# Who issues the upper two blocks of the stack of k: eight transfers a turn, from GpSimd's queue or from ScalarE's

## The chip, the cores and the metric

The kernel runs on one core of one Trainium2 chip. The metric is the device time of one execution in microseconds (us), lower is better. Times of single instructions below are from one execution that was recorded by the hardware profiler.

## The reference

One layer of a language model over 2 x 1024 tokens with a width of 512, in float32. A token's row is looked up, and a low-rank term is added to it (the name of a function is followed by what it computes):

```python
h = weight[x] + 2.0 * lora_A[x] @ lora_B
h = h + attn(layernorm(h), W_qkv, W_out)      # 16 heads of 32, causal softmax, T = 1024
h = h + ffn(layernorm(h), w_gate, w_up, w_down, up_reorder_index, down_reorder_index)
# attn: q, k, v = split(x @ W_qkv.T); softmax(mask(q @ k.T / sqrt(32))) @ v; @ W_out.T
# ffn:  rows of activations and weights rounded to fp8 with a scale per row,
#       t = silu(gate) * up, rounded again, then the down projection
```

## The kernel before, in words

The program has two parts. `attend` (from line 117) looks up the tokens, prepares the weights and does the attention; `feed` (from line 1160) does the output projection and the feed-forward layer, one tile of 128 tokens after the other. The change lies in `attend`.

**Turns.** The 16 heads are worked in 4 groups of 4 heads (4 x 32 = 128 partitions), for each of 2 sequences: 8 turns, `TURNS`, i = 0 to 7. While turn i attends (scores, exponentials, values), the engines also prepare turn i + 1: they project k, q and v for it, stack them, and find the maxima of its scores. A turn has 12 steps (`STEPS`: one block of 128 keys against up to 512 queries), and each step has 4 slots. `ORDER` is a table that says which pieces of preparation stand in which slot: in front of the first slot stand `k` half 0, the two `m` pieces and `k` half 1; `q` half 0 stands in slot 0 and `q` half 1 in slot 1 (`Q_SLOTS`); the first half of `v` stands in slot 6, and the first of the 48 pieces `s` (scores for the maxima) in slot 19. Every engine walks through the same table in the function `turns` (line 451): in each slot it does first its part of the attention, then the pieces of preparation. Within a slot nothing overtakes: an engine's instructions run in the order of the program.

**One piece `k` or `q`** is a product of 12 matmuls of 512 columns in one of three PSUM banks `work` (line 714). ScalarE copies the bank to `qk`, rounded to a shorter float (the eviction, line 886), and VectorE writes what the rounding lost beside it (line 1083) and frees the bank.

**The stacks.** The scores' product needs, for each head, three blocks of 32 partitions above each other: for q the rounded half, the rest, and the rounded half again, for k the rounded half, the rounded half and the rest (96 partitions in all), so that one matmul gives all three terms. The function `stack` (line 472) builds them by transfers from `qk` in SBUF to `q_stack` or `k_stack` in SBUF, one transfer of 32 partitions x 4 KB (128 KB) for each block and head. `STACKED` (line 244) cuts them in three parts: the 12 transfers of q and the first block of k (4) are issued on SP's queue, the second and third block of k (8) on GpSimd's:

```python
STACKED = [("q", (0, 1, 2)), ("k", (0,)), ("k", (1, 2))]
```

Before it issues, an engine waits in `stack_waits` (line 465) until VectorE has freed both banks of that piece, and until the scores of the turn before the last no longer need the old stack. GpSimd also makes a small tile `go` (line 610) as a mark of its own ahead of its transfers.

**Who waits for the stack of k.** ScalarE's eviction of v's first half (line 898) writes over the k half of `qk`, so it waits until all 12 transfers of k have landed; the pieces `s` on TensorE wait for all 24.

**The attention's steps.** In slots 0 and 1 of a step TensorE makes the scores of two heads each (lines 820 and 823) in one of two PSUM tiles `scoresT`, and ScalarE takes the exponential (line 982), called here exp(step, pair). TensorE must wait for the exponential that frees the tile:

```python
pe.wait_ge(probs_made, i * 2 * NS + max(2 * s + hp - 1, 0))   # line 816
```

So the scores of step 1, pair 1, start only after exp(0, 1), which is ScalarE's work in slot 1, behind q's first half. GpSimd adds up the exponentials (line 414), 10 adds a turn, and scales the output (line 623). ScalarE issues some transfers itself: lines 838, 844, 851, 858, 861, 871 and 875.

Of the kernel before, what the change touches and what calls it, by code (L numbers as in the profile page):

```python
# [30 lines left out]
ALU = mybir.AluOpType  # L31
# [8 lines left out]
P = 128  # L40
# [16 lines left out]
NC = S // C  # L57
# [45 lines left out]
def allocators(nc, ctx, block):  # L103

    def sb(name, shape, dt=F32):
        return ctx.enter_context(nc.sbuf_tensor(f"{block}_{name}", shape, dt))

    def ps(name, shape, dt=F32):
        return ctx.enter_context(nc.psum_tensor(f"{block}_{name}", shape, dt))

    def sem(name):
        return ctx.enter_context(nc.semaphore(f"{block}_{name}"))

    return sb, ps, sem


def attend(nc, ctx, identf, identb, xT, late, w_rows, woT, attn_in, feed_weights, x, tok_w, lora_a, lora_b,
           w_qkv, w_out, w_gate, w_up, w_down, down_idx, h_dram, attnT_dram, w_dram, wguT_dram, wscale_dram):

    sb, ps, sem = allocators(nc, ctx, "attn")  # L120

    onesf = sb("onesf", [P, HD])
# [10 lines left out]
    max_rows = sb("max_rows", [2 * GH * QT, P])  # L133
    out_copy = sb("out_copy", [P, C])
    rdenom = sb("rdenom", [P, C])
    go = sb("go", [P, 1])
    mask_keys = sb("mask_keys", [P, P], BF16)
    mask_queries = sb("mask_queries", [P, P], BF16)
    tok_ids = sb("tok_ids", [P, NT], I32)
# [73 lines left out]
    work_free = [sem(f"work_free{u}") for u in range(NB)]  # L213
    qk_hi = sem("qk_hi")

    stack_in = [[sem(f"{y}_stack_in{u}") for y in ("q", "k", "k_pool")] for u in range(2)]
    go_made = sem("go_made")
    part_max_made = sem("part_max_made")
    neg_max_made = sem("neg_max_made")
    max_rows_in = [sem(f"max_rows_in{u}") for u in range(2)]  # L220
# [203 lines left out]
    def stacked(i, k):  # L424

        return (i // 2 + 1) * 16 * GH * len(STACKED[k][1])
# [19 lines left out]
    def freed(eng, *numbers):  # L446

        for n in numbers:
            eng.wait_ge(work_free[n % NB], n // NB + 1)
# [15 lines left out]
    def stack_waits(eng, i, kind):  # L465

        freed(eng, NUMBER[i, kind, 0])
        if i >= 2:
            eng.wait_ge(scoresT_made, (i - 1) * 2 * NS)
        freed(eng, NUMBER[i, kind, 1])  # L470

    def stack(eng, u, which):

        kind, blocks = STACKED[which]
        y = "qk".index(kind)
        to = (q_stack, k_stack)[y][u]
        parts = ((0, 0, 1), (0, 1, 0))[y]
        for r in blocks:
            for h in range(GH):
                eng.dma_start(to[r * HD:(r + 1) * HD, h, :].bitcast(F32),  # L480
                              qk[h * HD:(h + 1) * HD, y, parts[r], :].bitcast(F32)
                              ).then_inc(stack_in[u][which], 16)
# [85 lines left out]
    def _(pool):  # L568
        def gather_token(m):
            if m >= EMBS:  # L570
                pool.wait_ge(h_made, m - EMBS + 1)
                pool.wait_ge(l_turned, m - EMBS + 1)
            for rows, table in ((lrow, lora_a), (emb, tok_w)):
                pool.indirect_dma_start(
                    out=rows[:, m % EMBS, :], out_offset=None, in_=table,
                    in_offset=bass.IndirectOffsetOnAxis(ap=tok_ids[:, m:m + 1], axis=0),
                ).then_inc(emb_in[m % EMBS], 16)

        def make_rstd(m):
            u = m % 2  # L580
            pool.wait_ge(mean_made, m + 1)
            if m >= 2:
                pool.wait_ge(xn_made, m - 1)
            pool.tensor_tensor(var_eps[:, u:u + 1], mean_var[:, u, 1:2], eps[:, :], ALU.add
                               ).then_inc(var_made, 1)
            pool.wait_ge(var_made, m + 1)
            pool.tensor_tensor(rstd[:, u:u + 1], var_eps[:, u:u + 1], minus_half[:, :], ALU.pow
                               ).then_inc(rstd_made, 1)
# [13 lines left out]
                ).then_inc(pair_in[k % ROWS], 16)  # L602

        def prepare(i, kind, c, n):
            if kind == "k" and c == NC - 1:
                if i >= 1:
                    pool.wait_ge(go_made, i)
                stack_waits(pool, i, kind)

                pool.tensor_tensor(go[:, :], onesf[:, 0:1], onesf[:, 0:1], ALU.mult  # L610
                                   ).then_inc(go_made, 1)
                stack(pool, i % 2, 2)
            elif kind == "th":
                make_rstd(c)
            elif kind == "tg":
                gather_token(c)
            elif kind == "uload" and UNITS[c][0] == "gu":
                gather_unit(c)
# [27 lines left out]
        for n, (out, value) in enumerate(  # L646
# [12 lines left out]
                           ).then_inc(masks_made, 1)  # L659
        pool.wait_ge(half_made, 2)  # L660
        turns(prepare, attend_slot, finish, 11)

    @block.tensor
# [168 lines left out]
    def _(act):  # L832
# [44 lines left out]
        def prepare(i, kind, c, n):  # L877
            u = None if n is None else n % NB
            if kind in ("q", "k"):
                y = "qk".index(kind)  # L880
                act.wait_ge(work_made, n + 1)
                if c == 0 and i >= 1:

                    for k in ((0,), (1, 2))[y]:
                        act.wait_ge(stack_in[(i - 1) % 2][k], stacked(i - 1, k))
                act.activation(qk[:, y, 0, c * C:(c + 1) * C], work[u][:, :], ACT.Copy).then_inc(qk_hi, 1)  # L886
            elif kind == "w":
                act.wait_ge(work_made, n + 1)
                if c == 0 and i >= 1:
# [45 lines left out]
            elif kind == "uturn":  # L935
                kind, at, part = UNITS[c]
# [67 lines left out]
        def finish(i):  # L1004
            copy_denom(i, NC - 1)

        turns(prepare, attend_slot, finish, 0)

    @block.vector
# [539 lines left out]
```

## Time and profile before

| | us |
|---|---|
| median of 3 runs | 919.55 |
| lowest and highest of them | 916.95 to 920.2 |
| the profiled execution: its own time | 923.82 |
| the profiled execution: span of its instructions | 922.0 |

| engine | busy, us | share of the span |
|---|---|---|
| TensorE (matmul) | 767.2 | 83% |
| VectorE | 655.1 | 71% |
| GpSimd | 472.7 | 51% |
| ScalarE | 436.3 | 47% |

The span is the time from the first to the last instruction; 1.8 us of the execution's own time lie around it. An engine counts as busy while it computes; time in which its queue issues a transfer is shown in rows of its own, as ACTq for ScalarE and SPq for SyncE, while GpSimd's issues are shown as POOL. The mean granted clock of TensorE was 0.912 of full speed.

### The profile page before, as it was taken

How to read it: one execution, taken by the hardware profiler on the slowest of the kernel's cores; microseconds unless marked ns; L12 is line 12 of the kernel's file. 1: busy time of each engine (PE TensorE's matmuls, PEld its weight loads, DVE VectorE, ACT ScalarE, POOL GpSimd, SP SyncE). 2: the span in 40 equal slices, each digit the busy share in tenths (PEclk: the TensorE clock that was granted, in tenths of full speed). 3: DMA queues.
4: the chain of work that ended last, by engine and by line, in shares of the span. 5: the costliest groups of instructions: out<-in, count | busy, mean ns of one | idle time of the engine just before them, and what ended most of it. 6: DMA issues, size and time to landing. Idle time of an engine off the chain costs nothing. (4 is left out here: it accounts for less than half of the span.)

```text
span 922.0 us, 11720 instructions
## 1 busy us (share of the span) xinstructions
PE 767.2 (83%) x4182; PEld 449.8 (49%) x4197; DVE 655.1 (71%) x971; ACT 436.3 (47%) x607; POOL 472.7 (51%) x356
## 2 busy tenths in 40 slices
PE   3899997988989699899899799888547898888864
PEld 1365664555456356456456456544214455444431
DVE  5737846847766884784784684684727999999992
ACT  1212137327516633733733633636325767777652
POOL 6743241955676293493593493590112465565633
PEclk9997597989899799899899899897879999999996
DMA  7553364225317215415415334351011111210000
GB/s 222 150 143 121 110 178 149 58 53 144 115 36 192 71 55 125 128 43 126 128 43 129 102 90 114 108 186 59 12 57 46 58 48 57 69 47 23 12 34 23
DMA packets 51504, 84.45 MB, mean 92 GB/s; under 512 B 20813, under 2 KB 29799, under 8 KB 50295
## 3 DMA queue, kind: packets, MB, share of 16 engines
q1 hardware_dynamic: 28727, 52.77, 18.9%
q0 software_dynamic: 6624, 18.49, 8.1%
q10 hardware_dynamic: 16096, 12.45, 4.7%
q8 instruction: 33, 0.54, 0.2%
q14 instruction: 24, 0.20, 0.1%
HBM read 36.48 MB, written 21.77 MB: 63 GB/s over the span
## 5 line engine op out<-in xcount | busy, mean ns | idle before, releaser
L414 POOL TENSOR_TENSOR attn_probs<-attn_probs 128x2048 f32<-128x2048 f32 (+3 forms) x70 | 231.4, 3305 | 117.2 <-ACT attn_probs L982 97.9
L1113 DVE TENSOR_REDUCE attn_part_max<-attn_work 128x1 f32<-128x512 f32 (+3 forms) x384 | 192.2, 546 | 52.3 <-PE attn_work L739 30.6
L982 ACT ACTIVATE attn_probs<-attn_scoresT 128x1024 f32<-128x1024 f32 (+1 forms) x192 | 151.5, 809 | 122.8 <-PE attn_scoresT L823 69.0
L739 PE MATMUL attn_work<-attn_k_stack,attn_q_stack 96*128 96x512 f32 (+3 forms) x384 | 145.8, 440 | 22.1 <-DVE attn_part_max L1113 14.0
L714 PE MATMUL attn_work<-xT,attn_w 128*128 128x512 f32 x576 | 153.8, 419 | 8.2 <-DVE attn_qk L1083 8.2
L820 PE MATMUL attn_scoresT<-attn_q_stack,attn_k_stack 98*128 98x512 f32 (+3 forms) x384 | 131.3, 419 | 9.3 <-ACT attn_probs L982 6.2
L714 PEld LDWEIGHTS attn_work<-xT,attn_w 128*128 128x128 f32 x576 | 111.3, 200 | 42.6 <-DVE attn_qk L1083 10.3
L739 PEld LDWEIGHTS attn_work<-attn_k_stack,attn_q_stack 96*128 96x128 f32 x384 | 77.7, 213 | 80.8 <-issue 32.3
L1483 PE MATMUL feed_gu<-xT,feed_xT 128*128 128x352 bf16 x512 | 83.5, 317 | 25.2 <-DVE feed_gu_sb L1385 25.2
L1083 DVE TENSOR_TENSOR attn_qk<-attn_work,attn_qk 128x512 fp32r<-128x512 f32 x32 | 22.1, 691 | 101.2 <-ACT attn_qk L886 101.2
L820 PEld LDWEIGHTS attn_scoresT<-attn_q_stack,attn_k_stack 98*128 98x128 f32 x384 | 76.8, 210 | 29.6 <-ACT attn_probs L982 13.9
L777 PE MATMUL attn_outT<-attn_probs,attn_v 128*32 128x512 f32 (+3 forms) x768 | 85.8, 526 | 5.9 <-ACT attn_probs L982 5.3
L1483 PEld LDWEIGHTS feed_gu<-xT,feed_xT 128*128 128x128 bf16 x512 | 48.7, 99 | 58.0 <-DVE feed_gu_sb L1385 32.7
L1472 PE MATMUL feed_proj<-late,xT 128*128 128x512 f32 x128 | 60.1, 613 | 16.2 <-PEq L95 15.4
L742 PE MATMUL attn_work<-attn_mask_keys,identb 128*128 128x128 bf16 x256 | 62.7, 247 | 0.0
L886 ACT ACTIVATE attn_qk<-attn_work 128x512 fp32r<-128x512 f32 x32 | 19.1, 597 | 89.1 <-PE attn_work L714 89.1
L1141 DVE RECIPROCAL attn_rdenom<-attn_rdenom 128x128 f32<-128x128 f32 x64 | 57.0, 923 | 4.0 <-ACT attn_rdenom L1002 4.0
L823 PE MATMUL attn_scoresT<-attn_mask_queries,identb 128*128 128x128 bf16 x256 | 59.3, 237 | 0.0
L1385 DVE SCALAR_TENSOR_TENSOR feed_gu_sb<-feed_gu,feed_x_scale,late 128x1408 f32<-128x1408 f32 x32 | 53.7, 1677 | 3.6 <-PE feed_gu L1483 3.6
L623 POOL TENSOR_TENSOR attn_out_copy<-attn_out_copy,attn_rdenom 128x512 f32<-128x512 f32 x16 | 27.1, 1695 | 41.4 <-DVE attn_rdenom L1141 41.4
L1507 PE MATMUL feed_down<-late,feed_tT 128*128 128x512 bf16 x161 | 41.0, 406 | 6.7 <-ACT feed_tT L1327 6.0
L1472 PEld LDWEIGHTS feed_proj<-late,xT 128*128 128x128 f32 x128 | 23.7, 196 | 42.6 <-issue 41.0
(120 smaller groups left out, 1133.6 us busy)
## 6 DMA issues: line engine op xcount, KB each, us to landing
attn_q_stack<-attn_qk SPq DMA_DIRECT2D x96, 128.0 KB
attn_k_stack<-attn_qk POOLq DMA_DIRECT2D x64, 128.0 KB, 4.8
w_scratch<-attn_w SPq DMA_DIRECT2D x4, 1536.0 KB, 6.2
attn_w<-w_scratch SPq DMA_DIRECT2D x4, 1536.0 KB, 7.8
h_scratch<-attn_probs SPq DMA_DIRECT2D x16, 256.0 KB, 2.5
attn_k_stack<-attn_qk SPq DMA_DIRECT2D x32, 128.0 KB, 4.0
attnT_scratch<-attn_out_copy SPq DMA_DIRECT2D x16, 256.0 KB, 2.4
out_dram<-feed_y SPq DMA_DIRECT2D x16, 256.0 KB, 2.0
```

Source lines behind the costliest of these rows:

```text
L414: eng.tensor_tensor(sums_at(s), sums_at(s), probs[:, PROBS_SLOT[s], :, 0:nq], ALU.add).then_inc(probs_added, 1)
L714: mm = pe.matmul(bank[:, :], w[:, y, wp, kc, :], xT[:, xp, kc, c * C:(c + 1) * C], start=(m == 0 and kc == 0), stop=(m == 2 and kc == KC - 1))
L739: mm = pe.matmul(bank[:, 0:nk], q_stack[u][0:3 * HD, h, t * P:(t + 1) * P], k_stack[u][0:3 * HD, h, k0:k0 + nk], start=True, stop=not diag ...
L742: mm = pe.matmul(bank[:, nk - P:nk], identb[:, :], mask_keys[:, :], start=False, stop=True)
L777: mm = pe.matmul(outT[h * HD:(h + 1) * HD, q0 - c * C:q0 - c * C + nq], v[i % 2][:, j, h * HD:(h + 1) * HD], probs[:, PROBS_SLOT[s], h, 0: ...
L820: mm = pe.matmul(scoresT[hp][:, h2, 0:nq], k_stack[u][0:3 * HD + 2, h, j * P:(j + 1) * P], q_stack[u][0:3 * HD + 2, h, q0:q0 + nq], start= ...
L823: mm = pe.matmul(scoresT[hp][:, h2, 0:P], identb[:, :], mask_queries[:, :], start=False, stop=True)
L982: act.activation(probs[:, PROBS_SLOT[s], hp * 2:hp * 2 + 2, 0:nq], scoresT[hp][:, :, 0:nq], ACT.Exp, scale=SM_SCALE).then_inc(probs_made, 1)
L1113: dve.tensor_reduce(part_max[:, k0 // C, h, t:t + 1], work[u][:, 0:nk], AX_X, ALU.max, negate=True).then_inc(work_free[u], 1)
L1141: dve.reciprocal(rdenom[:, cols], rdenom[:, cols]).then_inc(rdenom_made, 1)
L1472: mm = pe.matmul(proj[:, :], attn_in[:, u, k, :], woT[:, k, :], start=(k == 0), stop=(k == KC - 1))
L1483: mm = pe.matmul(gu[:, k, 0:GC], xT[:, m % 2, kc, :], wguT[:, kc, begin:begin + GC], start=(kc == 0), stop=(kc == KC - 1))
```

## The change

The eight transfers of k's second and third block leave GpSimd's program together with the tile `go`, its semaphore and the waits ahead of them. ScalarE issues the same eight transfers, right behind its eviction of q's first half, after the waits of `stack_waits` for k. The semaphore of these transfers is renamed. The waits of those that use the stack are the same.

```diff
-    go = sb("go", [P, 1])
...
-    stack_in = [[sem(f"{y}_stack_in{u}") for y in ("q", "k", "k_pool")] for u in range(2)]
-    go_made = sem("go_made")
+    stack_in = [[sem(f"{y}_stack_in{u}") for y in ("q", "k", "k_act")] for u in range(2)]
...
         def prepare(i, kind, c, n):
-            if kind == "k" and c == NC - 1:
-                if i >= 1:
-                    pool.wait_ge(go_made, i)
-                stack_waits(pool, i, kind)
-
-                pool.tensor_tensor(go[:, :], onesf[:, 0:1], onesf[:, 0:1], ALU.mult
-                                   ).then_inc(go_made, 1)
-                stack(pool, i % 2, 2)
-            elif kind == "th":
+            if kind == "th":
                 make_rstd(c)
...
                 act.activation(qk[:, y, 0, c * C:(c + 1) * C], work[u][:, :], ACT.Copy).then_inc(qk_hi, 1)
+                if (kind, c) == ("q", 0):
+                    stack_waits(act, i, "k")
+                    stack(act, i % 2, 2)
             elif kind == "w":
```

How the instructions stand on ScalarE where one turn ends and the next begins (the transition from turn 4 to 5), before: the eviction of q's first half is the first L886 behind L1002 and one L982, the L982 behind it is exp(0, 1), and L898 is the eviction of v's first half.

```order
L995 ACTIVATE attn_out_copy<-attn_outT 128x512
L886 ACTIVATE attn_qk<-attn_work 128x512 x2
L1002 ACTIVATE attn_rdenom<-attn_work 128x512
L982 ACTIVATE attn_probs<-attn_scoresT 128x1024
L886 ACTIVATE attn_qk<-attn_work 128x512
L982 ACTIVATE attn_probs<-attn_scoresT 128x1024
L886 ACTIVATE attn_qk<-attn_work 128x512
L982 ACTIVATE attn_probs<-attn_scoresT 128x2x384 x2
L898 ACTIVATE attn_qk<-attn_work 128x512
```

And now, in the changed program (its lines are numbered lower: L876 is the eviction, L975 the exponential, L478 the transfer, L891 the eviction of v):

```order
L988 ACTIVATE attn_out_copy<-attn_outT 128x512
L876 ACTIVATE attn_qk<-attn_work 128x512 x2
L995 ACTIVATE attn_rdenom<-attn_work 128x512
L975 ACTIVATE attn_probs<-attn_scoresT 128x1024
L876 ACTIVATE attn_qk<-attn_work 128x512
L478 DMA attn_k_stack<-attn_qk 32x1024 x8
L975 ACTIVATE attn_probs<-attn_scoresT 128x1024
L876 ACTIVATE attn_qk<-attn_work 128x512
L975 ACTIVATE attn_probs<-attn_scoresT 128x2x384 x2
L891 ACTIVATE attn_qk<-attn_work 128x512
```

The eight transfers stand between the eviction of q's first half and exp(0, 1); everything else keeps its place.

On GpSimd at the same kind of place, before:

```order
L414 TENSOR_TENSOR attn_probs<-attn_probs 128x4x128
L610 TENSOR_TENSOR attn_go<-attn_onesf 128x1
L480 DMA attn_k_stack<-attn_qk 32x1024 x8
L599 DMA late<-in_L_ffn_w_gate_dram,attn_didx 128x512
L599 DMA late<-in_L_ffn_w_up_dram,attn_didx 128x512
L414 TENSOR_TENSOR attn_probs<-attn_probs 128x4x384
```

And now:

```order
L412 TENSOR_TENSOR attn_probs<-attn_probs 128x4x128
L597 DMA late<-in_L_ffn_w_gate_dram,attn_didx 128x512
L597 DMA late<-in_L_ffn_w_up_dram,attn_didx 128x512
L412 TENSOR_TENSOR attn_probs<-attn_probs 128x4x384
```

GpSimd goes from the last add of one turn straight to its gathers of weights and the first add of the next.

## Rows read from the trace of the kernel before

**Rows 1.** A turn: span, busy PE, PEld, DVE, ACT, POOL, PEclk; then GpSimd's adds.

```profile
280.00:355.00 75.00, 62.74 (x379) 38.36 (x378) 55.38 (x84) 38.84 (x52) 42.90 (x23) 0.91 0.37 98
...
L414 POOL TENSOR_TENSOR attn_probs<-attn_probs 128x2048 f32<-128x2048 f32 (+3 forms) x70 | 231.4, 3305 | 117.2 <-ACT attn_probs L982 97.9
```

**Rows 2.** Timeline, ScalarE, from 281.6 us: start, duration, engine, line [idle before <-releaser].

```profile
281.60 0.60 ACT L886 ACTIVATE attn_qk<-attn_work 128x512 fp32r<-128x512 f32 x1 [1.81 <-PE attn_work L714]
282.27 1.02 ACT L982 ACTIVATE attn_probs<-attn_scoresT 128x1024 f32<-128x1024 f32 x1
285.12 0.60 ACT L886 ACTIVATE attn_qk<-attn_work 128x512 fp32r<-128x512 f32 x1 [1.83 <-PE attn_work L714]
285.67 1.51 ACT L982 ACTIVATE attn_probs<-attn_scoresT 128x768 f32<-128x768 f32 x2
290.26 0.60 ACT L898 ACTIVATE attn_qk<-attn_work 128x512 f32<-128x512 f32 x1 [3.08 <-PE attn_work L714]
```

**Rows 3.** Timeline, TensorE, from 285.4 us.

```profile
285.44 0.42 PE L820 MATMUL attn_scoresT<-attn_q_stack,attn_k_stack 98*128 98x384 f32 x1
...
287.17 3.06 PE L714 MATMUL attn_work<-xT,attn_w 128*128 128x512 f32 x12
```

**Rows 4.** Timeline, GpSimd, from 278.4 us.

```profile
278.38 0.19 POOL L610 TENSOR_TENSOR attn_go<-attn_onesf 128x1 f32<-128x1 f32 x1 [7.95 <-DVE attn_qk L1083]
278.86 3.98 POOL L480 DMA_DIRECT2D attn_k_stack<-attn_qk  x8 [0.28 <-issue]
289.10 1.04 POOL L599 DMA_INDIRECT late<-in_L_ffn_w_gate_dram,attn_didx  x1 [6.27 <-DVE attn_unit_rounded L1075]
```

**Rows 5.** The transfers of line 480, all turns: ns min/median/max of one issue.

```profile
L480 SPq DMA_DIRECT2D attn_q_stack<-attn_qk x96: 507/592/1230, 60.3 to 577.3; - x96
...
DMA to landing us min/median/max: 2.2/4.5/6.7
```

**Rows 6.** Timeline, ScalarE, where its queue issues transfers itself.

```profile
398.23 1.03 ACT L982 ACTIVATE attn_probs<-attn_scoresT 128x1024 f32<-128x1024 f32 x1 [2.84 <-PE attn_scoresT L823]
398.24 0.34 ACTq L838 DMA_DIRECT2D late<-in_L_ffn_w_down_dram  x1
...
594.30 2.67 ACTq L861 DMA_DIRECT2D xT<-attnT_scratch  x4
597.07 1.02 ACT L982 ACTIVATE attn_probs<-attn_scoresT 128x1024 f32<-128x1024 f32 x1 [2.20 <-PE attn_work L742]
```

**Rows 7.** Timeline, VectorE, from 285.8 us.

```profile
285.75 0.69 DVE L1083 TENSOR_TENSOR attn_qk<-attn_work,attn_qk 128x512 fp32r<-128x512 f32 x1 [2.83 <-ACT attn_qk L886]
286.36 1.21 DVE L1069 SCALAR_TENSOR_TENSOR late<-late 128x1024 f32<-128x1024 f32 x1
...
300.64 2.29 DVE L1100 TENSOR_TENSOR xT<-late,xT 128x1024 fp32r<-128x1024 f32 x1
```

**Rows 8.** Timeline, SyncE's queue, from 278.3 us.

```profile
278.30 3.35 SPq L480 DMA_DIRECT2D attn_k_stack<-attn_qk  x4
286.52 7.86 SPq L480 DMA_DIRECT2D attn_q_stack<-attn_qk  x12
```

**Rows 9.** Timeline, ScalarE, first turn's k and q.

```profile
56.14 0.60 ACT L886 ACTIVATE attn_qk<-attn_work 128x512 fp32r<-128x512 f32 x1 [2.18 <-PE attn_work L714]
58.93 0.60 ACT L886 ACTIVATE attn_qk<-attn_work 128x512 fp32r<-128x512 f32 x1 [2.19 <-PE attn_work L714]
59.42 0.25 ACT L909 ACTIVATE attn_rdenom<-attn_outT 16x128 f32<-16x128 f32 x1
```

**Rows 10.** TensorE at half clock: stretch, PE busy, PEclk, DMA, GB/s; sum of nine stretches.

```profile
267.79:271.20 3.41, 3.41 (x12) 0.50 0.02 5
...
sum 71.66, PE 51.87; mean PE 5.76
```

**Rows 11.** Timeline, TensorE, ahead of the first of them.

```profile
267.42 0.43 PE L777 MATMUL attn_outT<-attn_probs,attn_v 128*32 128x128 f32 x8 [1.89 <-ACT attn_probs L982]
267.77 4.61 PE L714 MATMUL attn_work<-xT,attn_w 128*128 128x512 f32 x12
```

## The prediction

> **What bounds the kernel now.** I first read the busy time of one turn as a stretch [rows 1]: of 75.0 us TensorE is busy for 62.7, VectorE for 55.4, GpSimd for 42.9 and ScalarE for 38.8. Nobody is full; each waits for the next in short hand-overs, with TensorE nearest to the limit. GpSimd has room: ahead of its adds it waits 117.2 us in all, 97.9 of them for ScalarE's exponentials. So a turn is a chain of hand-overs, and the question is on which of them the moved transfers stand.
>
> The timelines of the transition from turn 3 to turn 4 show it. ScalarE [rows 2] evicts q's first half at 281.60, starts exp(0, 1) 0.67 us later and evicts q's second half at 285.12, so its idle time in between is under 2 us. TensorE [rows 3] starts the scores of step 1, pair 1, at 285.44, and by line 816 these need exp(0, 1), which before ended at 283.29: a slack of 2.15 us. From there TensorE has work ready behind work: values, then v's first half at 287.17. VectorE [rows 7] subtracts for q's second half at 285.75 and is then busy with hardly a gap until 302.9. GpSimd [rows 4] stands outside: it waited 7.95 us for k's second half, issued eight transfers in 3.98 us and then waited another 6.27 us for VectorE. The seven transitions between turns repeat this pattern almost to a hundredth of a microsecond from the eviction of q on; a related one stands in the first turn [rows 9].
>
> **What is removed.** GpSimd loses 0.19 + 0.28 + 3.98 = 4.45 us a turn [rows 4]. Behind it stood 6.27 us of waiting for VectorE's rounded weights, or, in transitions without a gather, waiting for TensorE's values. The freed time turns into more waiting: gain 0. For the same reason a transfer that starts or lands a little differently gains nothing as such: its user, the eviction of v's first half, waited for TensorE's product, not for the stack (3.08 us idle until 290.26, released by line 714) [rows 2].
>
> The Trainium skill says something about that ("DMA: Bandwidth & Descriptors", Latency and other measured facts): a transfer issued by the hardware path of ScalarE or SyncE begins after some 600 ns, one issued through GpSimd after about 1 us. By that, as an estimate, the eight would land 0.4 us sooner after their issue; were the landing what ends a wait, the sum would be 8 x 0.4 = 3.2 us shorter than the one below. The row at 290.26 names another releaser, so I don't count it.
>
> **What is added: eight issues in ScalarE's stream.** Their price is not in the trace, since ScalarE never issued this transfer. The nearest row is the same transfer from SyncE: 592 ns at the median and 507 at the least, which the first of a train takes [rows 5]; GpSimd needed 3.98 / 8 = 0.50 us each [rows 4]. ScalarE's own issues of other shapes stand on both sides: 0.34 us for a load and 2.67 / 4 = 0.67 us in a train of four [rows 6]. From one issue to the next I add 0.04 us. I take SyncE's value, because transfer and kind of queue are the same: 0.51 + 7 x 0.59 + 7 x 0.04 = 4.92 us for eight. The bounds are 8 x (0.34 + 0.04) = 3.0 us below, and above SyncE's four for k, which took 3.35 us, so 8 x 0.84 = 6.7 us [rows 8].
>
> **Does it hold ScalarE?** Two things in [rows 6]. The issue may begin while the activation ahead of it still runs: the transfer at 398.24 starts 0.01 us behind the exponential at 398.23 that lasts 1.03 us. So the train overlaps the eviction, and starts at about 281.66. But the next activation does not start before the train has ended: four issues from 594.30 to 596.97, the exponential at 597.07, 0.10 us later.
>
> **One transition, step by step.** The train runs from 281.66 to 286.58. Its wait costs nothing: k's second half was freed by 278.3 [rows 8]. exp(0, 1) starts at 286.68 instead of 282.27, 4.41 us later, and ends at 287.70. TensorE starts the scores of step 1, pair 1, at about 287.75 instead of 285.44: **2.31 us late**; the slack of 2.15 us is used up. The eviction of q's second half, back to back behind the exponential, comes at 287.60 instead of 285.12: **2.48 us late**. VectorE's subtraction and SyncE's 12 transfers of q follow by as much. VectorE is then busy without a gap, so it cannot make up for it; TensorE, 2.31 us late, feeds and is fed by engines that are as late. I take 2.4 us for each of the 7 transitions: 16.8 us.
>
> The cover of what costs nothing: exp(1, 0) and exp(1, 1) end some 2.4 us later as well, before the next scores need them. The last of the eight is issued at about 286.0 and lands 4.5 us later at the median, 6.7 at the most [rows 5], so by 290.5 to 292.7, and the eviction of v's first half now comes at 290.26 + 2.31 = 292.57. If that cover went, the cost would be 0.1 us. On SyncE's queue the 12 transfers of q take 7.86 us [rows 8] and all shift alike; the reload of w behind them is needed only in the next transition. The first score piece `s` shifts by 2.3 and the landing of q by 2.5: at most 0.2 us more.
>
> **The first turn.** The eviction of q's first half is at 56.14, the second at 58.93, with ScalarE's copy for the next token (line 909) behind it at 59.42 [rows 9]. The train ends at 56.20 + 4.92 = 61.12, the second eviction comes at 61.22, 2.29 us late, and TensorE's next token waits for the copy: 2.3 us.
>
> **Sum.** 16.8 + 2.3 = 19.1 us. Against the profiled execution's own time this is 923.82 + 19.1 = 942.9 us. That execution was 4.3 us above the median of the runs, 919.55, so for the median I predict 919.55 + 19.1 = **938.7 us**.
>
> **Rivals.**
>
> *Issuing is nearly free.* The Trainium skill states ("DMA: Bandwidth & Descriptors", Issuing engines are not separate DMA queues) that transfers of all issuing engines run on the same 16 DMA engines, so that spreading them saves only the sequencer's time, usually small beside the transfer. By this rule the move would change about nothing in either direction. Worked out from rows: at ScalarE's cheapest issue, 0.34 us, the train lasts 3.0 us; exp(0, 1) ends at 281.66 + 3.0 + 0.10 + 1.02 = 285.78, TensorE is late by 0.4 and the eviction by 0.6 us, 8 x 0.5 = 4 us, so 923.5 us. If the train did not hold the activations at all, the result would be 919.6. For it: the overlap at 398.24. Against it: 592 ns in the median of 96 like transfers, and the activation that waits behind the train [rows 5, 6].
>
> *Dear issues or a slower clock.* At 0.84 us an issue the train lasts 6.7 us, 1.8 us more: 8 x 4.2 = 34, so 953 us. That value was measured while GpSimd issued beside SyncE, and nobody does so now. The clock is the other way up. TensorE now pauses for 2.3 us in a dense stretch. It fell to 1.2 GHz at 267.79 after a pause of 1.89 us [rows 10, 11], and twelve matmuls then took 4.61 us instead of 3.06, 1.55 us more. One such stretch in each of the 8 places would give 8 x 1.55 = 12.4 us more, 951 us. Against it: in later turns ScalarE waits for VectorE behind v's first half, which would hide a part.
>
> *Faster: the pauses keep the clock up.* Between 148 and 592 us TensorE spent 71.7 us in nine stretches at 1.2 GHz, 51.9 of them busy [rows 10]. If the later and looser work kept it at 2.4 GHz throughout, up to 51.9 / 2 = 26 us would come back, more than the 19.1 lost: 912.7 us. The point at which it decides is 73% of that (19.1 / 26). Against it: the one fall shown stands behind a pause, not behind dense work [rows 11], and TensorE was idle for 20 of the 71.7 us, so its clock was not the limit in all of them. I see no reason for most of it to go.
>
> **How the numbers follow.** The forecast has 75%: its own range goes from GpSimd's price of an issue (train 3.98 us, 1.5 us a place, 931.5) to the forecast with the clock's price in half of the places (945). Dear issues or slower clock: 14%. Nearly free: 6%. Faster by the clock: 3%. The rest, 2%, is for places where the delay is made up later. A difference of 0.5%, or 4.6 us, is about what a measurement of this kernel can tell from no change. Faster by more than that: 4%; within it: 7% (the nearly free case and a part of the clock's); slower: 89%. The range of 8 in 10 reaches from 930 to 949: it takes in GpSimd's price and a part of the dear case, and leaves out the cheap one.
>
> **What the profile after would show.** ScalarE's queue issues eight transfers from just behind the start of q's first eviction, 0.55 to 0.63 us apart; exp(0, 1) starts some 5.1 us behind that eviction (before 0.67), q's second half 6.0 (before 3.52); TensorE has a new idle time of some 2.3 us released by ScalarE's line for the exponential; the turns are longer by 2.4 us each; `feed` lasts as long as before. I am wrong in the price if the issues are far from 0.6 us; wrong in the mechanism if exp(0, 1) starts before the train ends; and wrong in the sum if the two are right and the turns are not 2.4 us longer: then the delay is made up downstream, or the clock moved.

## The result, and the profile after

The changed kernel takes 943.7 us in the median of 4 runs (941.9 to 950.12), against 919.82 (916.95 to 920.2) for the kernel before on the same chip: a ratio of 1.026, with a 95% interval of 1.0231 to 1.0289. It is 23.9 us slower (by the interval 21.2 to 26.6), where 19.1 were forecast; the time lies in the range. The profiled execution took 941.9 us, with a span of 939.9, and is the fastest of its four, and that of the kernel before, 923.82, was slower than any of its four. So shifts read from the two profiles come to less than 23.9: from span to span 17.9 us.

ScalarE around the same transition, in the timeline (start, duration, engine, line, idle time before and its releaser), as [rows 2] were:

```profile
293.24 0.60 ACT L876 ACTIVATE attn_qk<-attn_work 128x512 fp32r<-128x512 f32 x1 [1.82 <-PE attn_work L704]
293.32 5.09 ACTq L478 DMA_DIRECT2D attn_k_stack<-attn_qk  x8
298.53 1.02 ACT L975 ACTIVATE attn_probs<-attn_scoresT 128x1024 f32<-128x1024 f32 x1 [4.70 <-issue]
299.45 0.59 ACT L876 ACTIVATE attn_qk<-attn_work 128x512 fp32r<-128x512 f32 x1
```

The eight issues last 5.09 us, the exponential of step 0, pair 1, starts 0.12 us behind them, 5.29 us behind the eviction (before 0.67), and q's second half is evicted at +6.21 (before 3.52). The word "issue" as releaser of 4.70 us says that the engine waited for no semaphore: it was issuing.

TensorE in the same place, as [rows 3]:

```profile
297.03 0.23 PE L813 MATMUL attn_scoresT<-attn_mask_queries,identb 128*128 128x128 bf16 x1
299.61 0.63 PE L810 MATMUL attn_scoresT<-attn_q_stack,attn_k_stack 98*128 98x384 f32 x1 [2.35 <-ACT attn_probs L975]
...
300.87 1.94 PE L767 MATMUL attn_outT<-attn_probs,attn_v 128*32 128x512 f32 x8
```

There is the new pause, 2.35 us, with the exponential as releaser. In the page's groups all pauses ahead of these scores stand in one line (busy, mean | idle, releaser). Before, at line 820, and now, at line 810:

```profile
L820 PE MATMUL attn_scoresT<-attn_q_stack,attn_k_stack 98*128 98x512 f32 (+3 forms) x384 | 131.3, 419 | 9.3 <-ACT attn_probs L982 6.2 <-DMA attn_q_stack<-attn_max_rows 3.1
L810 PE MATMUL attn_scoresT<-attn_q_stack,attn_k_stack 98*128 98x512 f32 (+3 forms) x384 | 130.3, 414 | 25.6 <-ACT attn_probs L975 22.4
```

The matmul behind the pause took 0.63 us, where one of that size took 0.42 before it [rows 3]. The granted clock tells why. The first row is about a turn, as in [rows 1] (span, busy PE, PEld, DVE, ACT, POOL, then the granted clock), the second the stretch right behind the pause:

```profile
291.64:369.93 78.29, 63.60 (x379) 38.50 (x378) 53.83 (x84) 38.74 (x52) 39.30 (x14) 0.91 0.36 94
299.70:303.11 3.41, 3.41 (x13) 1.23 (x14) 3.00 (x4) 1.86 (x3) 0.00 (x0) 0.50 0.33 73
```

TensorE's clock falls to 1.2 GHz right behind the new pause, and so it does in all seven transitions, for 3.4 or 6.8 us each. Before, no such stretch began within 15 us of a transition's first eviction of q. In the first turn one of 3.4 us stood there already, and it is 6.8 us long now. From one first eviction of q to the next this turn is 3.3 us longer than its 75.1 of before (281.60 to 356.73, now 293.24 to 371.66), not 2.4.

The transfers of line 478, all turns, as [rows 5]: nanoseconds of one issue, least, median and greatest:

```profile
L478 ACTq DMA_DIRECT2D attn_k_stack<-attn_qk x64: 514/612/942, 56.4 to 590.1; - x64
L478 SPq DMA_DIRECT2D attn_k_stack<-attn_qk x32: 507/591/618, 54.9 to 584.4; - x32
...
DMA to landing us min/median/max: 2.2/2.3/3.6
```

They land sooner than before (2.3 us at the median instead of 4.5), and in neither profile does a wait end with a landing of k's stack.

Where the time comes from shows best in how much later each turn's first eviction of q is than before. From turn to turn: 0.2, 4.5, 8.5, 11.6, 14.9, 17.8, 20.7, 20.1 us, and 17.9 at the end. The steps are 4.3, 4.0, 3.1, 3.3, 2.9 and 2.9, then -0.6. So most turns cost more than forecast, and one gave something back. A single step of this list is uncertain by 1 to 2 us: in the experiment with one wait below, which alters nothing before turn 5, the steps ahead of it already come to -0.1, -0.9 and -1.5, with 10.2 us less at 1.2 GHz along the way in that execution. The step of -0.6 is beyond that, and has its cause on VectorE. The kernel before, VectorE and then GpSimd:

```profile
499.35 1.21 DVE L1069 SCALAR_TENSOR_TENSOR late<-late 128x1024 f32<-128x1024 f32 x1
500.60 4.40 DVE L1075 SCALAR_TENSOR_TENSOR attn_unit_rounded<-late 128x1024 bf16<-128x1024 f32 x1
...
500.35 3.56 POOL L414 TENSOR_TENSOR attn_probs<-attn_probs 128x1536 f32<-128x1536 f32 x1 [4.51 <-PE attn_outT L777]
```

And the changed kernel at the same instructions:

```profile
523.93 1.22 DVE L1068 SCALAR_TENSOR_TENSOR attn_unit_rounded<-late 128x1024 bf16<-128x1024 f32 x1
...
524.97 3.51 POOL L412 TENSOR_TENSOR attn_probs<-attn_probs 128x1536 f32<-128x1536 f32 x1 [20.95 <-PE attn_outT L767]
```

Before, GpSimd's add began 0.25 us ahead of the rounding, and the rounding took 4.40 us, up to 1.09 behind the add's end. After, the delayed values let the add begin 1.04 us behind the rounding's start, and the rounding took 1.22. The Trainium skill ("SBUF — State Buffer", Who interferes with whom) has it that VectorE and GpSimd share one port pair as an exclusive lock, that a VectorE instruction with two inputs in SBUF, as this one has, contends with a GpSimd instruction that reads SBUF, and that the order of issue decides who blocks. The two pairs of rows agree with that.

### The profile page after: what moved, and what is told of

It reads as the page before. It is cut to its first block and busy times, and to the rows that moved or that the text cites. A ratio compares the mean times of both kernels' runs of the same rounds, so it can differ in the third digit from the quotient of the medians.

```text
span 939.9 us, 11706 instructions
## 1 busy us (share of the span) xinstructions
PE 776.5 (83%) x4182; PEld 452.3 (48%) x4197; DVE 649.6 (69%) x971; ACT 434.7 (46%) x607; POOL 437.7 (47%) x284
## 5 line engine op out<-in xcount | busy, mean ns | idle before, releaser
L975 ACT ACTIVATE attn_probs<-attn_scoresT 128x1024 f32<-128x1024 f32 (+1 forms) x192 | 151.9, 809 | 154.7 <-PE attn_scoresT L813 70.1
L704 PE MATMUL attn_work<-xT,attn_w 128*128 128x512 f32 x576 | 159.7, 431 | 8.4 <-DVE attn_qk L1076 8.4
L704 PEld LDWEIGHTS attn_work<-xT,attn_w 128*128 128x128 f32 x576 | 115.9, 208 | 49.8 <-issue 14.6
L767 PE MATMUL attn_outT<-attn_probs,attn_v 128*32 128x512 f32 (+3 forms) x768 | 89.5, 545 | 7.8 <-ACT attn_probs L975 4.7
L1465 PE MATMUL feed_proj<-late,xT 128*128 128x512 f32 x128 | 61.4, 624 | 11.0 <-PEq L95 10.2
L876 ACT ACTIVATE attn_qk<-attn_work 128x512 fp32r<-128x512 f32 x32 | 19.1, 596 | 78.5 <-PE attn_work L704 73.4
L597 POOL DMA_INDIRECT late<-in_L_ffn_w_gate_dram,attn_didx x11 | 10.8, 978 | 86.0 <-DVE attn_unit_rounded L1068 84.6
```

Source lines behind the costliest of these rows:

```text
L704: mm = pe.matmul(bank[:, :], w[:, y, wp, kc, :], xT[:, xp, kc, c * C:(c + 1) * C], start=(m == 0 and kc == 0), stop=(m == 2 and kc == KC - 1))
L767: mm = pe.matmul(outT[h * HD:(h + 1) * HD, q0 - c * C:q0 - c * C + nq], v[i % 2][:, j, h * HD:(h + 1) * HD], probs[:, PROBS_SLOT[s], h, 0: ...
L975: act.activation(probs[:, PROBS_SLOT[s], hp * 2:hp * 2 + 2, 0:nq], scoresT[hp][:, :, 0:nq], ACT.Exp, scale=SM_SCALE).then_inc(probs_made, 1)
L1465: mm = pe.matmul(proj[:, :], attn_in[:, u, k, :], woT[:, k, :], start=(k == 0), stop=(k == KC - 1))
```

## Experiments

Theory at this point: each place costs the time by which the train outlasts ScalarE's slack, plus a fall of the clock behind TensorE's pause, less what the rounding gave back. Ratios are against the kernel before, measured beside each run. It took 921.4 us beside the first four experiments, 921.16 beside the filled pause with the wait, the six transfers and the version faster than both, and 921.55 beside the other four.

**Is it leaving GpSimd's path, or ScalarE's time?** All twelve transfers of k on SyncE:

```diff
                 stack(sp, i % 2, "qk".index(kind))
+                if kind == "k":
+                    stack(sp, i % 2, 2)
...
-                if (kind, c) == ("q", 0):
-                    stack_waits(act, i, "k")
-                    stack(act, i % 2, 2)
```

> All 12 transfers of k from SyncE's queue: neither GpSimd nor ScalarE issues any. Theory (the loss is ScalarE held beyond its 2.15 us of slack): nothing is held, SyncE's 12 take 7.7 us from 278.3 on and end before q's 12 begin, so the time is that of the kernel before, 920 us (918 to 922), 24 us under the changed kernel. Rival (the loss comes with the eight leaving GpSimd's software path, whoever issues them: later landing, contention on the hardware path): it stays near the changed kernel, 935 to 945 us.

Measured: 918.97 us, ratio 0.998 (0.996 to 1.0).

```profile
273.85 7.50 SPq L478 DMA_DIRECT2D attn_k_stack<-attn_qk  x12
277.81 1.03 ACT L974 ACTIVATE attn_probs<-attn_scoresT 128x1024 f32<-128x1024 f32 x1
282.07 7.60 SPq L478 DMA_DIRECT2D attn_q_stack<-attn_qk  x12
```

SyncE's twelve for k end 0.7 us before its twelve for q begin, and exp(0, 1) is on time. Taking the transfers away from GpSimd costs nothing, and may bring 2 us; all of the loss is ScalarE's.

**The same eight issues in ScalarE's idle gaps.** For the stacks of turns 1 to 7, four behind each of the first two exponentials; the first turn stays as in the change. The new last argument of `stack` picks the block:

```diff
-                if (kind, c) == ("q", 0):
+                if (kind, c) == ("q", 0) and i == 0:
...
+                if s == 0 and i + 1 < TURNS:
+                    if hp == 0:
+                        stack_waits(act, i + 1, "k")
+                    stack(act, (i + 1) % 2, 2, (1 + hp,))
```

> ScalarE still issues all eight, but from turn 1 on four stand behind exp(0, 0) and four behind exp(0, 1), each train of 2.6 us in an idle gap of 1.8 to 2.8 us that begins while the exponential runs; the first turn stays as in the change. Theory: only the first turn's place still costs (4.5 us by the profile), so 924 to 926 us; exp(0, 1) starts 0.7 to 0.9 us behind q's eviction. Rival (every issue on ScalarE costs its 0.64 us wherever it stands): 943 us as the change.

Measured: 923.26 us, ratio 1.0022 (1.0006 to 1.0039).

```profile
281.73 2.80 ACTq L478 DMA_DIRECT2D attn_k_stack<-attn_qk  x4
284.63 0.60 ACT L876 ACTIVATE attn_qk<-attn_work 128x512 fp32r<-128x512 f32 x1 [1.96 <-PE attn_work L704]
285.16 1.03 ACT L975 ACTIVATE attn_probs<-attn_scoresT 128x1024 f32<-128x1024 f32 x1
285.16 2.56 ACTq L478 DMA_DIRECT2D attn_k_stack<-attn_qk  x4
288.01 0.60 ACT L876 ACTIVATE attn_qk<-attn_work 128x512 fp32r<-128x512 f32 x1 [1.82 <-PE attn_work L704]
```

Both evictions here still have TensorE as releaser, not the issues. The fourteen half trains cost nothing that can be seen, though the run came out 0.7 us below the expected 924; what is left against the run of SyncE alone, 4.3 us, is for the most part the first turn. The profiles have it as 3.6 us between the q of the first and of the next turn (0.5 us early became 3.1 late). The forecast had 2.3 for it.

**Half of the train, beside GpSimd's half.** Block 1 goes back to GpSimd, ScalarE issues block 2:

```diff
-    STACKED = [("q", (0, 1, 2)), ("k", (0,)), ("k", (1, 2))]
+    STACKED = [("q", (0, 1, 2)), ("k", (0,)), ("k", (1,)), ("k", (2,))]
...
+                stack(pool, i % 2, 2)
...
-                    stack(act, i % 2, 2)
+                    stack(act, i % 2, 3)
```

> GpSimd issues k's second block (four), ScalarE only the third (four) at the place of the change. Theory with a threshold: the train lasts 2.6 us, exp(0, 1) starts at +2.7 instead of +0.67 and ends at +3.75, just within TensorE's need at +3.85, q's second half 0.1 us late: at most 0.2 us a place and no pause for the clock to fall in, 919 to 923 us. Rival (cost in proportion to the issues on ScalarE): half of the 24 us, 932 us.

Measured: 927.86 us, ratio 1.0078 (1.0048 to 1.0108), between the two expectations. The issues explain it:

```profile
L480 POOL DMA_DIRECT2D attn_k_stack<-attn_qk x32: 489/502/568, 55.2 to 571.8; - x32
L480 ACTq DMA_DIRECT2D attn_k_stack<-attn_qk x32: 514/645/1740, 56.1 to 575.9; - x32
```

GpSimd's keep their 0.50 us, but ScalarE's go up to 1.74 (the third in the first turn). In the seven transitions it is the second of each train that is slow: 1.28 to 1.71 us. A train of four lasts 3.2 to 3.8 us, no longer within the slack. In this transition:

```profile
283.19 2.06 POOL L480 DMA_DIRECT2D attn_k_stack<-attn_qk  x4 [0.58 <-issue]
...
285.70 3.22 ACTq L480 DMA_DIRECT2D attn_k_stack<-attn_qk  x4
289.05 1.02 ACT L985 ACTIVATE attn_probs<-attn_scoresT 128x1024 f32<-128x1024 f32 x1 [2.83 <-issue]
```

TensorE's pause was 0.47 to 0.94 us, and no clock fell behind it in the transitions.

**The same queue time with almost no data.** GpSimd issues the real eight, as before; ScalarE issues at the change's place eight transfers of 32 x 32 B that nobody reads:

```diff
+                if (kind, c) == ("q", 0):
+                    stack_waits(act, i, "k")
...
+                    for r in range(8):
+                        act.dma_start(tiny[0:HD, r * 8:(r + 1) * 8], onesf[r % 4 * HD:(r % 4 + 1) * HD, 0:8]
+                                      ).then_inc(tiny_in, 16)
```

> GpSimd issues the real eight as before; ScalarE issues eight transfers of 32 partitions x 32 bytes at the place of the change, from a constant tile to a tile that nobody reads. Theory (the issue holds ScalarE, not the data): if an issue of this size takes 0.35 us, the train is 3.0 us and exp(0, 1) is 0.3 to 0.6 us too late, 922 to 926 us; if it takes 0.6 us as the large one, 940 to 945 us as the change. In both, what is lost follows the train's length seen in the profile. Rival (the data of the eight on the hardware path cost): 920 us however long the train is.

Measured: 961.72 us, ratio 1.0445 (1.0424 to 1.0467), the slowest of all and over every expectation (920 to 945 us).

```profile
298.91 0.60 ACT L888 ACTIVATE attn_qk<-attn_work 128x512 fp32r<-128x512 f32 x1 [1.81 <-PE attn_work L716]
299.05 6.90 ACTq L896 DMA_DIRECT2D attn_tiny<-attn_onesf  x8
306.07 1.02 ACT L993 ACTIVATE attn_probs<-attn_scoresT 128x1024 f32<-128x1024 f32 x1 [6.56 <-DMA attn_tiny<-attn_onesf]
```

```profile
L896 ACTq DMA_DIRECT2D attn_tiny<-attn_onesf x64: 514/617/2079, 55.8 to 607.6; - x64
```

The median issue, 617 ns, is that of a transfer of 128 KB (612): the price is for the instruction, not for its bytes (both have 32 partitions; another number was not tried). Beside GpSimd's train the second and third took up to 2.08 us, so the train came to 6.5 to 7.1 us in the transitions. The longer train lifted the cost with it, so the rival by which the data of the eight costs is out: here the real eight stayed with GpSimd.

**Does the fall of the clock cost time?** The changed kernel with ten matmuls in TensorE's pause; their product is overwritten by v's first half, the rest of the computation is the same:

```diff
+            if (s, hp) == (1, 1) and i + 1 < TURNS:
+                n = NUMBER[i + 1, "v", 0]
+                pe.wait_ge(work_free[n % NB], n // NB)
+                for _ in range(FILL):
+                    pe.matmul(work[n % NB][:, :], w[:, 1, 0, 0, :], xT[:, 0, 0, 0:C], start=True, stop=True)
```

> The changed kernel, with ten more matmuls of 512 columns in TensorE's new pause of 2.3 us (their product goes to the bank that v's first half overwrites next). The computation is otherwise the same. Theory A, the fall of the clock behind the pause costs time: the stretch at 1.2 GHz that starts 6.2 to 7.7 us behind q's first eviction is gone or comes later, and 7 times 1.0 to 1.55 us come back: 933 to 937 us. Theory B, the fall is only moved (the changed kernel has as much time at 1.2 GHz between 120 and 630 us as the one before, 71.7 us in both), so it costs nothing net: 942 to 945 us. Theory C, the fill itself delays the scores behind it: over 945 us.

Measured: 943.37 us, ratio 1.0227 (1.0192 to 1.0263), which is theory B's number, but the profile says otherwise:

```profile
292.67 2.56 PE L809 MATMUL attn_work<-xT,attn_w 128*128 128x512 f32 x10
295.21 0.44 PE L816 MATMUL attn_scoresT<-attn_q_stack,attn_k_stack 98*128 98x384 f32 x1
```

The ten matmuls fill the pause and the scores behind them start 6.4 us behind the first eviction, as in the change, so the fill itself delays nothing. The fall behind the pause is gone in all seven transitions. Up to turn 4 the run gained on the changed kernel, 4.7 us by its eviction. Then came two things: a stretch of 13.7 us at 1.2 GHz some 21 us behind that eviction, with which 3 us were gone again, and the rounding of 4.40 us of the kernel before, back in place because GpSimd's add was early again (0.34 us ahead of it).

```profile
387.77:401.43 13.66, 13.43 (x62) 8.22 (x63) 8.37 (x12) 10.45 (x16) 3.81 (x3) 0.50 0.27 97
```

So the next two runs take the overlap at the rounding out.

**What the overlap costs.** The kernel before, and one wait:

```diff
         if j == 1:
             eng.wait_ge(values_made, i * NS + FIRST_STEP[c] + 1)
+            if (i, c) == (5, 0):
+                eng.wait_ge(unit_rounded_made, 15)
```

> The kernel before, in which GpSimd's first add for the second-last transition waits for VectorE's 15th rounding (500.60 in its trace, 4.40 us long beside an add of 3.56 us, where the changed kernel has 1.22 us). Theory A, in that turn the changed kernel gave back what this overlap costs: the rounding falls to 1.2 us and the run to 3.2 us less than the kernel before, ratio 0.9965. Theory B, the overlap costs nothing, since others set the time there, and the give-back has another cause: ratio 1.000 within 0.001. Theory C: the add that is held 1.5 us back delays the values: slower by up to 1.5 us.

Measured: 916.85 us, ratio 0.9944 (0.9923 to 0.9966). VectorE and GpSimd:

```profile
497.47 1.23 DVE L1077 SCALAR_TENSOR_TENSOR attn_unit_rounded<-late 128x1024 bf16<-128x1024 f32 x1
...
498.84 3.49 POOL L416 TENSOR_TENSOR attn_probs<-attn_probs 128x1536 f32<-128x1536 f32 x1 [6.14 <-DVE attn_unit_rounded L1077]
```

That one instruction of 4.40 us costs the kernel before 4.7 us (the interval is 3.1 to 7.1). The profile puts 4.0 of them into this turn.

**The filled pause and the wait together:** both diffs above on the changed kernel.

> The run with the filled pause, and the same wait of GpSimd's first add in the second-last transition, where that run had the rounding of 4.40 us that the changed kernel has not. The later or missing fall of the clock behind the pause is then seen without that overlap. Theory A, the clock's fall costs 3 to 5 us in all, which the returned overlap hid: 938 to 940.5 us. Theory B, time at 1.2 GHz only moves and costs nothing: 942 to 945 us.

Measured: 939.43 us, ratio 1.0186 (1.0152 to 1.022). The turn's stretch at full clock:

```profile
288.60:311.80 23.20, 21.00 (x131) 14.12 (x129) 16.76 (x17) 13.49 (x21) 12.25 (x6) 1.00 0.82 218
```

No fall of the clock behind the pause, and no overlap at the 15th rounding either, as in the changed kernel. Against the changed kernel it is 3.3 us faster from span to span, 4.3 by the medians and 6.8 by the ratios, and the two intervals don't overlap (1.0152 to 1.022, and 1.0231 to 1.0289). That is for theory A: a slow stretch right behind the pause costs 3 to 7 us in all. Slow time in all hardly differs between the two, so as far as these runs go it is a matter of its place: from each execution's span and mean granted clock (a share of 0.9 means that a fifth of the span ran at half clock), TensorE ran at 1.2 GHz for 144 to 201 us in the six executions here (median 168), and for 165 to 193 (median 171) in the four of the change.

**Which delay carries the cost?** The changed kernel with the train behind the exponential instead of ahead of it, in the seven transitions:

```diff
-                if (kind, c) == ("q", 0):
+                if (kind, c) == ("q", 0) and i == 0:
...
+                if (s, hp) == (0, 1) and i + 1 < TURNS:
+                    stack_waits(act, i + 1, "k")
+                    stack(act, (i + 1) % 2, 2)
```

> The changed kernel, with the eight transfers behind exp(0, 1) instead of ahead of it in the seven transitions; the first turn as in the change. exp(0, 1) is then on time (0.67 us behind q's first eviction) and TensorE has no pause; q's second half is evicted at about +5.9 instead of +3.5. Theory A, VectorE's chain from q's second half carries the delay as well, since it has no gap: about 7 x 2.4 us more than the kernel before, plus 3 in the first turn, 938 to 943 us. Theory B, TensorE's pause carries it all and q's second half has slack: only the first turn's 3 us stay, 923 to 926 us.

Measured: 937.86 us, ratio 1.0181 (1.0142 to 1.0219), just below theory A's 938 to 943.

```profile
290.45 1.03 ACT L975 ACTIVATE attn_probs<-attn_scoresT 128x1024 f32<-128x1024 f32 x1
290.53 5.09 ACTq L478 DMA_DIRECT2D attn_k_stack<-attn_qk  x8
295.67 0.60 ACT L876 ACTIVATE attn_qk<-attn_work 128x512 fp32r<-128x512 f32 x1 [4.20 <-issue]
```

The exponential is on time, TensorE has no pause before the scores of step 1, and its clock does not fall within 12 us of the eviction. Only q's second half is late, and that alone keeps some 70% of the loss (1.8 of 2.6%): VectorE waits for it 5.20 us.

```profile
296.30 0.69 DVE L1079 TENSOR_TENSOR attn_qk<-attn_work,attn_qk 128x512 fp32r<-128x512 f32 x1 [5.20 <-ACT attn_qk L876]
```

**Four and six of the eight.** The others go to SyncE, so that GpSimd issues none (the new last argument picks transfers out of the eight):

```diff
+                if kind == "k":
+                    stack(sp, i % 2, 2, (0, 4))
...
-                    stack(act, i % 2, 2)
+                    stack(act, i % 2, 2, (4, 8))
```

> The changed kernel with four of the eight transfers on ScalarE at the change's place and four on SyncE behind its own four for k; GpSimd issues none. The train lasts 4 x 0.62 = 2.5 us, so exp(0, 1) starts at about +2.6 and ends at +3.65, before TensorE asks for it (+3.84), and q's second half is on time. Theory A, a delay within the slack of 2.15 us costs nothing: 919 to 923 us. Theory B, the cost is in proportion to the transfers: half of 23.9, 932 us. Theory C, ScalarE's issues are slowed by others' as beside GpSimd (1.3 to 1.7 us for the second of the train in the half-and-half run): train 3.5 us, about 927 us.

Measured with four: 918.8 us, ratio 0.9969 (0.9945 to 0.9993).

```profile
282.15 2.59 ACTq L477 DMA_DIRECT2D attn_k_stack<-attn_qk  x4
284.87 1.03 ACT L976 ACTIVATE attn_probs<-attn_scoresT 128x1024 f32<-128x1024 f32 x1 [2.20 <-issue]
285.79 0.59 ACT L877 ACTIVATE attn_qk<-attn_work 128x512 fp32r<-128x512 f32 x1
```

> The changed kernel with six of the eight transfers on ScalarE at the change's place and two on SyncE. The train lasts 0.6 x 6 + 6 x 0.03 = 3.8 us: exp(0, 1) at +3.9, a new pause of TensorE of 1.1 us, q's second half at +4.85, 1.3 us late. Theory A, each place costs what the train outlasts the slack, 8 x 1.3 = 10 us above the four-transfer run (918.8): 927 to 931 us. Theory B, in proportion to the transfers, 6/8 of 23.9: 937 to 941 us. Theory C, only the full train of eight crosses a threshold: 919 to 922 us.

Measured with six (the diff above with 2 for 4): 929.74 us, ratio 1.0093 (1.006 to 1.0126).

```profile
284.54 3.87 ACTq L477 DMA_DIRECT2D attn_k_stack<-attn_qk  x6
288.53 1.02 ACT L976 ACTIVATE attn_probs<-attn_scoresT 128x1024 f32<-128x1024 f32 x1 [3.48 <-PE attn_scoresT L814]
289.45 0.59 ACT L877 ACTIVATE attn_qk<-attn_work 128x512 fp32r<-128x512 f32 x1
```

With four the exponential is 2.0 to 2.2 us late and costs nothing: the slack that was read from [rows 2, 3] is real. Six cost 10.9 us more. (In the row of six the page names TensorE as releaser; it had long been done, and the exponential stands 0.12 us behind the train, as in the others.)

**All of them side by side.** For each run I add up over the eight places how much later the second eviction of q follows the first than in the kernel before, and set what lies above the run of four (1.4 us of such delay, ratio 0.9969) against the difference in time, taken from the ratios at 920 us:

| run | eviction late, sum us | ratio | time above / delay above the run of four |
|---|---|---|---|
| six | 12.8 | 1.0093 | 11.4 / 11.4 = 1.0 |
| half beside GpSimd | 10.0 | 1.0078 | 10.0 / 8.6 = 1.2 |
| behind the exponential | 19.2 | 1.0181 | 19.5 / 17.8 = 1.1 |
| filled pause, with the wait | 21.5 | 1.0186 | 20.0 / 20.1 = 1.0 |
| the change | 21.5 | 1.026 | 26.8 / 20.1 = 1.3 |
| tiny transfers beside GpSimd | 36.0 | 1.0445 | 43.8 / 34.5 = 1.3 |

Each microsecond by which q's second half is late costs about one. The two dearer rows are those in which TensorE's pause is over 2 us and the clock falls behind it in the transitions. Two cautions. The rounding of 4.40 us is in the run of four and in the first three rows, and not in the last three. Against a run of four without it these are dearer by up to 4.7 us: 1.2, 1.6 and 1.4. The order stays. And the table does not hold the slow time still: from granted clock and span, the median time at 1.2 GHz was 151 us in the run of four, 146 with six, 141 in the half-and-half run, 182 behind the exponential, 168 with the filled pause, 171 in the change and 190 with the tiny transfers. So the price of one microsecond is 1 give or take some tenths, and how the rest divides between slow clock and TensorE's pause can't be read from it.

**A version faster than both.** All of k on SyncE and GpSimd's add held behind the rounding (the diff of the first experiment and the one of the wait):

> All twelve of k on SyncE, and GpSimd's first add in the second-last transition waits for VectorE's 15th rounding. Theory A, both gains add up (0.998 and 0.9944): ratio 0.992, 914 to 916 us. Theory B, the looser GpSimd already shifts that add, so only one of them counts: 0.994 to 0.998.

Measured: 912.17 us, ratio 0.9908 (0.9881 to 0.9935), 9 us below the kernel before. That is more than the 914 to 916 us expected, but what the two gains make together (0.998 x 0.9944 = 0.9924) lies in the interval.

## Why the prediction was right, and where its sizes were off

**The price of an issue** was right: 0.61 us each, 5.05 us for the train in the transitions, against 0.59 plus 0.04 and 4.92. The measured step from one issue to the next is 0.63 to 0.64, so the 0.04 in between, for which the prediction names no row, was 0.02 to 0.03. In the first turn, where SyncE and ScalarE issue at one time, the train lasted 5.54.

**That the train holds the activations** was right, and so were exp(0, 1) at +5.1 to +5.3 (forecast 5.1) and q's second half at +6.0 to +6.2 (forecast 6.0). Those two and the slack of 2.15 us are the mechanism, and the run of four, which uses up the slack to the last, confirms it (exp(0, 1) 2.1 us later, no cost).

**The slower clock was put among the rivals, and it belonged to the forecast.** The forecast of 19.1 us lies below the interval of the result, 21.2 to 26.6, so its sum was short by more than the noise. The step that failed is "TensorE, 2.31 us late, feeds and is fed by engines that are as late. I take 2.4 us for each": it puts the clock behind the pause at nothing, and only the upper end of the forecast's own range has it, in half of the places. The row with the pause of 1.89 us and the slow stretch behind it [rows 10, 11] applied to a pause of 2.35 us in every place. Its price of 1.55 us a place, 12.4 in all, was too high, though: 3 to 7 us is what the filled pause gave back. Why it is less was not tested. Theory B of the filled pause took it that slow time only moves, 71.7 us between 120 and 630 us in either profile. That comparison misleads: it leaves out the stretch of the kernel before that begins at 622.77 us, and that profile is one of its slower executions. By granted clock and span the kernel before ran at 1.2 GHz for 151 us in the median of the 53 executions beside the experiments, and the changed kernel for 171, so some 20 us of slow time were added. Among 47 of those 53 (six had over 180 us of slow time and are left out) the time rises by 0.27 us with each microsecond at 1.2 GHz; by that, as an estimate, the 20 us are worth 5, in line with the filled pause.

**"The delay is made up later"** had 2%. In one turn it was: the overlap that the kernel before has at 500.60 us is gone, worth 3.2 us in the shifts and 4.7 when removed alone. The first turn was off the other way, some 4 us instead of 2.3. The second eviction there came 2.9 us late, since the train lasted 5.54. The rest stays open, and it may be the clock: in the run of six the eviction was 2.4 us late in that place and the next turn only 0.8 us later, with 27.3 us instead of 37.5 in the long slow stretch between.

**"Gain 0" for the relief of GpSimd** holds within the measurement: 0.998 and 0.997 in the runs of SyncE alone and of four, 2 to 3 us below the kernel before, with intervals that just reach 1.0 or end shortly below.

The balance against the kernel before, 23.9 us: 21.5 for the evictions that are late (19.1 forecast), 3 to 7 for the clock, less 3 to 5 for the rounding and 2.5 for what the runs without GpSimd's issues gained. The middles make 20, so some 4 us stay open. The interval of the result is 5.3 us wide, and each term has one of its own. A part of the open 4 us is likely TensorE's pause itself, which the run behind the exponential doesn't have, but that was not separated. That the forecast for the time missed by 5 us only is in part luck: the rounding and GpSimd's relief, both put at nothing, took back some 6 us of what the sum lacked.

**The rival "nearly free"** lost by some 20 us at this place and was right at another. The Trainium skill ("DMA: Bandwidth & Descriptors", Issuing engines are not separate DMA queues) has it that spreading transfers over issuing engines saves only the sequencer's time, usually small beside the transfer. The run in the idle gaps agrees (+0.2%, first turn included); the change does not, since 5.1 us of sequencer time stood ahead of two activations that others waited for.

## What to carry to other kernels

A transfer that ScalarE issued took its time like an instruction, as long for 32 B a partition as for 4 KB: count the issues, multiply by what one takes in the trace, and compare with the slack of the first and of the second instruction behind them, not with the engine's idle share. Moving the train past the first waiter helps little if the second has no slack; splitting it over the gaps, or giving it to a queue that computes nothing, made it free here. And when a delay moves one engine against another, look for instructions of one length before and another after: one rounding of 4.40 instead of 1.22 us was worth some 5 us, and holding the add back by one wait brought 0.6%.

## What was unexpected of the hardware

- Beside GpSimd's trains ScalarE's issues are slower, and not the other way round: the second of a train took 1.28 to 1.71 us (half and half) and 1.32 to 2.08 (tiny transfers) instead of 0.61, while GpSimd kept 0.50. In the half-and-half run's transition shown, GpSimd had ended its issues at 285.25, and ScalarE's train began at 285.70, so the slow second issue (286.33 to 287.61) fell on transfers in flight, SyncE's among them, not on issues. Why it is slow was not tested.
- A transfer of 32 x 32 B takes ScalarE as long to issue as one of 32 x 4,096 B: 617 and 612 ns at the median. That holds for 32 partitions; its load of another shape [rows 6] took 0.34 us.
- VectorE's rounding took 1.22 us alone, and ended 1.09 us behind the end of GpSimd's add when that had started 0.25 us sooner.
